# Adjacency blocks of a graph kernel: row marks and weighted rows made for four groups of edges at a time, and the per-group wait for a PSUM slot moved to SyncE

**Profiler page.** One profiled execution on the slowest core, in us unless ns is written; L12 is line 12 of the kernel. 1 busy time (PEld: TensorE's weight loads), 2 busy tenths in 40 slices (PEclk: granted clock), 3 DMA queues, 4 the chain that ended last, 5 costly groups with the idle time before them and its releaser, 6 DMA issues. The chain is left out here.

```text
span 1902.7 us, 24568 instructions
## 1 busy us (share of the span) xinstructions
PE 1714.4 (90%) x7453; PEld 1076.4 (57%) x7454; DVE 955.8 (50%) x2835; ACT 349.1 (18%) x766; POOL 487.8 (26%) x454
## 2 busy tenths in 40 slices
PE   7299898995888887799899997899999999999998
PEld 3044335463555555544444455777677677677675
DVE  8944765476999999988666657100000000000002
ACT  0111111121111111001211134122122122122123
POOL 4777777773000000080111100400000000034005
PEclk9999899998878888899999998999999999999999
DMA  8000750013000000020400043747205500520003
GB/s 246 2 2 2 249 168 18 24 24 77 1 1 1 1 1 1 1 56 1 155 1 1 0 177 128 227 185 284 107 17 193 198 17 17 198 71 17 22 17 119
DMA packets 76144, 143.82 MB, mean 76 GB/s; under 512 B 21669, under 2 KB 23333, under 8 KB 71849
## 3 DMA queue, kind: packets, MB, share of 16 engines
q1 hardware_dynamic: 49415, 118.11, 18.1%
q0 software_dynamic: 18976, 10.95, 2.4%
q10 hardware_dynamic: 7682, 13.87, 2.1%
HBM read 107.45 MB, written 35.39 MB: 75 GB/s over the span
## 5 line engine op out<-in xcount | busy, mean ns | idle before, releaser
L2181 PEld LDWEIGHTS et_ps_h<-ex_turned,arena 128*128 128x128 f32 x3072 | 348.2, 193 | 15.4 <-issue 15.4
L2181 PE MATMUL et_ps_h<-ex_turned,arena 128*128 128x128 f32 x3072 | 348.5, 276 | 4.2 <-issue 4.2
L401 POOL DMA_INDIRECT sorted_edges<-fa_records,fa_edge_slot x313 | 317.0, 1013 | 123.3 <-issue 100.5
L2191 PE MATMUL et_ps_y<-arena,et_hidden_t 128*128 x768 | 337.5, 592 | 0.0
L2096 DVE TENSOR_SCALAR ex_turned<-et_ps_t,ex_ln_g,ex_ln_b 128x128 f32<-128x128 f32 x96 | 32.8, 403 | 582.3 <-PE et_ps_t L2163 582.3
L1203 PE MATMUL ad_ps<-ad_to,ad_row 128*128 128x320 f32 x352 | 168.9, 480 | 85.4 <-DVE ad_row L1168 63.3
L2191 PEld LDWEIGHTS et_ps_y<-arena,et_hidden_t 128*128 128x128 f32 x768 | 142.2, 190 | 160.7 <-issue 160.7
L1205 PE MATMUL ad_ps<-ad_to,ad_row 128*128 128x320 f32 x704 | 194.3, 364 | 0.0
L1168 DVE TENSOR_SCALAR ad_row<-iota,ad_edges 128x128 fp32r<-128x128 f32 x640 | 190.3, 337 | 0.0
L1203 PEld LDWEIGHTS ad_ps<-ad_to,ad_row 128*128 128x128 f32 x352 | 78.4, 223 | 173.5 <-issue 172.7
L1205 PEld LDWEIGHTS ad_ps<-ad_to,ad_row 128*128 128x128 f32 x704 | 148.4, 240 | 0.3
(11 more groups left out here) (434 smaller groups left out, 1863.6 us busy)
## 6 DMA issues: line engine op xcount, KB each, us to landing
arena<-L_ffn_W SPq DMA_DIRECT2D x16, 4096.0 KB, 19.0
slot_rows<-fa_zeros SPq DMA_DIRECT2D x1, 7424.0 KB, 28.0
slot_out<-fa_zeros SPq DMA_DIRECT2D x1, 7168.0 KB, 50.3
slot_out<-et_y ACTq DMA_DIRECT2D x24, 256.0 KB, 2.0
et_rows_in<-slot_rows ACTq DMA_DIRECT2D x24, 256.0 KB, 2.7
sorted_edges<-fa_records,fa_edge_slot POOLq DMA_INDIRECT x313
arena<-x SPq DMA_DIRECT2D x1, 2240.0 KB
neighbour<-fa_Wv SPq DMA_DIRECT2D x10, 224.0 KB
```

The costliest lines, as they stand in the source:

```text
L401: nc.gpsimd.indirect_dma_start(g.sorted_edges, bass.IndirectOffsetOnAxis(ap=self.edge_slot[0:rows, e:e + 1], axis=0), self.records[0:rows, ...
L2181: last = pe.matmul(ps_h[:, f % 2, i, :], x.weights[:, at:at + P], turned[:, k, :], start=(k == 0), stop=(k == KD - 1))
L2191: last = pe.matmul(ps_y[:], hidden_t[:, i, :], x.weights[:, bass.ds(buffer * (2 * HALF) + (HALF + i * D), D)], start=(i == 0), stop=(i == ...
```

**Old kernel.**

| what | value |
|---|---|
| median of 3 runs | 1902.93 us (1901.85 to 1903.29) |
| profiled execution, its own time / its span | 1904.47 us / 1902.7 us |
| first work of VectorE for the stage (L1165), last matmul of the stage | 450.23 us, about 807.4 us |
| VectorE busy from 600 to 650 us | 50.00 us of 50.00, 200 instructions |
| TensorE in the same stretch | 38.96 us of 50.00, granted clock 0.86 |
| granted clock from 500 to 600 us | 0.80 |
| TensorE waits from 455 to 806 us: for VectorE L1168 / for its own issue / for ScalarE L1176 | 47.1 / 11.6 / 4.1 us |
| L1165, x320 | 375 ns mean duration |
| L1166, x320 | 280 ns |
| L1168, x640 | 337 ns |
| VectorE tensor_tensor, 125x512 f32, most lines | 678 to 708 ns |

**Task.**

```python
edge_index = jnp.stack([src, dst])
xn = _layernorm(x, axis=-1)
x = x + _L0_gnn_ref(xn, src, dst, deg, ...) + _L0_mix_ref(xn[None], ...)[0]
...
x = x + _L1_gnn_ref(xn, edge_index, edge_weight, ...) + _L1_mix_ref(xn[None], ...)[0]

# inside _L0_gnn_ref: every edge counts one
neigh_sum = jax.ops.segment_sum(x[edge_src], edge_dst, num_segments=n)
# inside _L1_gnn_ref: every edge has its weight
agg = jax.ops.segment_sum(h[src_f] * norm[:, None], dst_f, num_segments=n) + b_conv
```

**Modification.** VectorE makes row marks for four groups (a quad) in one tensor_tensor comparison of 128x512, with the position field spread over 128 elements by a stride of zero, and each of the two weighted rows for the quad in one tensor_tensor product of those marks with a spread weight field. The one-hots stay one tensor_scalar per group. Eight buffers of one group become three of four groups. A semaphore `marked` tells that marks and one-hots are there, `made` that the weighted rows are. SyncE reads the quads' registers as well, waits for `freed` group by group and raises `allowed`, which TensorE waits for against a constant; six quads are let through before SyncE issues the loads of the stage, the others behind them. TensorE still reads the register for the slot.

```diff
--- before.py
+++ after.py
@@ -1114,27 +1114,44 @@
 def adjacency(nc, A, g, x, arena):
 
 
-    BUFS = 8
+    BUFS, GATED = 3, 6
     with ExitStack() as stack:
         m = Memory(nc, stack, "ad_")
         edges = m.sb("edges", [P, SLOTS_PER_P, FIELDS])
-        to = m.sb("to", [P, BUFS, ONE_HOT], F32R)
-        row = m.sb("row", [P, BUFS, 1 + PARTS, P], F32R)
+        to = m.sb("to", [P, BUFS, QUAD, ONE_HOT], F32R)
+        row = m.sb("row", [P, BUFS, 1 + PARTS, QUAD, P], F32R)
         ps = m.psum("ps", [P, RING, 2, 512])
         totals = arena[:, 0:2 * T * DST].rearrange("p (m b n) -> p m b n", m=2, b=T)
         weights = totals[:, 0]
-        loaded, made, used, freed, moved, looped, arrived = (m.sem(n) for n in (
-            "loaded", "made", "used", "freed", "moved", "looped", "arrived"))
+        loaded, marked, made, used, freed, allowed, moved, looped, arrived = (m.sem(n) for n in (
+            "loaded", "marked", "made", "used", "freed", "allowed", "moved", "looped", "arrived"))
         block = stack.enter_context(nc.Block(no_gpsimd_drain=True))
 
-        def field(t, f):
-
-            return g.first_edges[:, t, f:f + 1] if t < FIRST else edges[:, t, f:f + 1]
+        def field(j, f):
+
+            part = (g.first_edges if j * QUAD < FIRST else edges)[:, j * QUAD:(j + 1) * QUAD, f]
+            return part.unsqueeze(2).broadcast_to([P, QUAD, P])
+
+        def digit(engine, quad, u):
+            return engine.snap((quad >> (u * DIGIT)) & ((1 << DIGIT) - 1))
+
+        def load_quad(engine, j):
+            return engine.value_load(g.group_quads[0:1, j:j + 1], min_val=1, max_val=(1 << QUAD * DIGIT) - 1)
 
         @block.sync
         def _(sp):
             sorted_edges = g.sorted_edges.rearrange("(p s) f -> p s f", p=P)
             sp.dma_start(edges[:, FIRST:], sorted_edges[:, FIRST:]).then_inc(loaded, 16)
+
+            def gate(quads):
+
+                for j in quads:
+                    quad = load_quad(sp, j)
+                    for u in range(QUAD):
+                        sp.wait_ge(freed, digit(sp, quad, u))
+                        sp.sem_inc(allowed, 1)
+
+            gate(range(GATED))
             sp.wait_ge(loaded, 16)
             for cut in ROW_CUTS:
                 sp.dma_start(g.xn[cut], g.neighbour.rearrange("(t p) d -> p t d", p=NT)[cut]).then_inc(arrived, 16)
@@ -1142,6 +1159,7 @@
             load_row(sp, arena[:, late:late + D], A["L0_gnn_gamma"], arrived)
             sp.dma_start(arena[0:EXPERTS_0, late + 2 * D:late + 3 * D], A["L0_ffn_Wg"]).then_inc(arrived, 16)
             sp.dma_start(x.gate_b[:], A["L0_ffn_bg"].rearrange("(e a) -> e a", a=1)).then_inc(arrived, 16)
+            gate(range(GATED, NG // QUAD))
             sp.wait_ge(arrived, 80)
 
         @block.gpsimd
@@ -1156,16 +1174,23 @@
         def _(dve):
             v = nc.vector
             dve.wait_ge(g.first_loaded, 16)
-            for t in range(NG):
-                u = t % BUFS
-                if t == FIRST:
+            for j in range(NG // QUAD):
+                u = j % BUFS
+                if j * QUAD == FIRST:
                     dve.wait_ge(loaded, 16)
-                if t >= BUFS:
-                    dve.wait_ge(used, t - BUFS + 2)
-                v.tensor_scalar(to[:, u, :], g.iota[:], field(t, 1), None, ALU.is_equal)
-                v.tensor_scalar(row[:, u, 0, :], g.iota[:, 0:P], field(t, 0), None, ALU.is_equal)
+                if j >= BUFS:
+                    dve.wait_ge(used, (j - BUFS + 1) * QUAD + 1)
+                rows = [row[:, u, n] for n in range(1 + PARTS)]
+                numbers = g.iota[:, 0:P].unsqueeze(1).broadcast_to([P, QUAD, P])
+                v.tensor_tensor(rows[0], numbers, field(j, 0), ALU.is_equal).then_inc(marked, 1)
+                for i in range(QUAD):
+                    t = j * QUAD + i
+                    own = (g.first_edges if t < FIRST else edges)[:, t, 1:2]
+                    last = v.tensor_scalar(to[:, u, i], g.iota[:], own, None, ALU.is_equal)
+                last.then_inc(marked, 1)
+                dve.wait_ge(marked, 2 * j + 1)
                 for n in range(PARTS):
-                    last = v.tensor_scalar(row[:, u, 1 + n, :], g.iota[:, 0:P], field(t, 0), field(t, 2 + n), ALU.is_equal, ALU.mult)
+                    last = v.tensor_tensor(rows[1 + n], rows[0].bitcast(F32), field(j, 2 + n), ALU.mult)
                 last.then_inc(made, 1)
 
         @block.scalar
@@ -1195,20 +1220,23 @@
         def _(pe):
             pe.sem_inc(used, 1)
 
-            def product(t, bucket):
-                u, slot = t % BUFS, bucket & (RING - 1)
+            def product(j, u, slot):
+                at = j % BUFS
                 ps_w, ps_c = (ps[:, bass.ds(slot, 1), i, 0:ONE_HOT].squeeze(1) for i in range(2))
-                pe.wait_ge(freed, bucket)
-                pe.wait_ge(made, t + 1)
-                pe.matmul(ps_c, row[:, u, 0, :], to[:, u, :], start=False, stop=False, skip_group_check=True)
+                pe.wait_ge(allowed, j * QUAD + u + 1)
+                if u == 0:
+                    pe.wait_ge(marked, 2 * j + 2)
+                pe.matmul(ps_c, row[:, at, 0, u, :], to[:, at, u, :], start=False, stop=False, skip_group_check=True)
+                if u == 0:
+                    pe.wait_ge(made, j + 1)
                 for n in range(PARTS):
-                    last = pe.matmul(ps_w, row[:, u, 1 + n, :], to[:, u, :], start=False, stop=False, skip_group_check=True)
+                    last = pe.matmul(ps_w, row[:, at, 1 + n, u, :], to[:, at, u, :], start=False, stop=False, skip_group_check=True)
                 last.then_inc(used, 1)
 
             for j in range(NG // QUAD):
-                quad = pe.value_load(g.group_quads[0:1, j:j + 1], min_val=1, max_val=(1 << QUAD * DIGIT) - 1)
+                quad = load_quad(pe, j)
                 for u in range(QUAD):
-                    product(QUAD * j + u, pe.snap((quad >> (u * DIGIT)) & ((1 << DIGIT) - 1)))
+                    product(j, u, pe.snap((quad >> (u * DIGIT)) & (RING - 1)))
 
 
 FT = DFF // P
```

**Outcome.** The kernel now needs 4.7% less time.

The changed kernel takes 1813.12 us (1811.22 to 1814.24), the kernel before 1902.39 us beside it: ratio 0.953, 95% interval 0.9513 to 0.9546, so 89 us less. The forecast was 1820 us, within 1807 to 1848.

What follows compares the result with a forecast made beforehand. VectorE was taken to bound the adjacency stage: 1903 - 87 (shorter quads) + 2 (end of stage) + 2 (TensorE's clock) = 1820 us, 8 times in 10 within 1807 to 1848.

Steps and rivals of the forecast that it cites:

- The bound: Adjacency stage: VectorE has no gap and sets the time, 352 groups at 1.01 us taking the stage's 357 us.
- The price of the long operation: VectorE's 512-element tensor_tensor: next start after 0.60 us, so 3.03 us a quad, 87 us less; at 0.69 some 20 more.
- The spread fields: Fields read by VectorE's tensor_tensor, spread over 128 elements: should cost nothing by themselves.
- The tail: End of the stage: TensorE has nearly four groups left after the last quad is made, about 2 us more.
- The clock: TensorE at low clock (granted 0.80) needs 3.5 us a quad against VectorE's 3.03; buffers partly level it, 2 us more.
- The wait on SyncE: Register waits move to idle SyncE; if its work exceeds 4.02 us a quad, slower: 4.2 gives about 1919 us, chance 0.03.

**Why the prediction was right.**

The main cause, shown: VectorE set the pace of the stage before and sets it after, without a gap in either, and it needs 3.00 us for four groups instead of 4.02. With only the twelve short operations a quad (four groups of edges) put back, and all else of the change kept, the kernel took 1909.1 us beside 1906.3 us of the kernel before: the whole 89 us hang on them.

Point by point:

- The bound. The forecast took VectorE's time as the stage's time. It was: VectorE's work for the stage fell from 356.1 to 264.8 us and the stage from 358.8 to 268.7 us.
- The price of the long operation. It was forecast as 0.60 to 0.61 us between starts, read in another stage, rather than the 0.69 us of its duration. The starts are 0.60 us apart. With the duration the forecast would have been 1841 us, 28 us too high. The Trainium skill, VectorE: DVE Perf Modes, § The perf-mode tier table, puts a 32-bit tensor_tensor at one element a cycle and tensor_scalar at two, by which the change looks like a loss per element. The traces agree (1.04 ns an element against (0.30 - 0.19) / 192 = 0.57 ns), and still the change gains, because a start costs too: four short marks take 0.78 us and the long one 0.60. By the same distances a start costs a one-scalar tensor_scalar about 0.12 us (0.19 - 128 x 0.00057) and a tensor_tensor about 0.07 us, an estimate from these traces. The Trainium skill, VectorE: DVE Perf Modes, § The TRN2 errata, has a reason of this kind, a fixed cost for each instruction.
- The spread fields "should cost nothing". With 32 bits they don't: 0.60 us here with a step of zero, and 0.60 us without one in the attention stage. With 16-bit data they do: 0.61 us with an innermost step of zero, 0.35 us with the groups innermost.
- Where the 1.02 us a quad come from. Cut into twelve short tensor_tensor the kernel took 53 us more than the changed one and 3.61 us a quad. So 0.61 us are the length, and 0.41 us are the kind of operation: a tensor_scalar with two scalars from memory and two operations costs 0.26 us, a tensor_tensor of the same 128 elements 0.20. With the marks alone put back it took 16 us more, so by subtraction the weighted rows bring 73 us. The forecast had the sum right without this division.
- The tail. Forecast 2 us more behind VectorE's last row; measured 1.1 us (2.73 to 3.83 us). TensorE is done with the last quad 2.15 us after VectorE's last row (713.43 to 715.58 us), but in the kernel before it also had a group left, 1.06 us (806.33 to 807.39 us), which the forecast of 2 us did not take off.
- The clock. This step was wrong. It took the granted clock of the kernel before (0.80) over to the changed one, so that TensorE would be slower than VectorE for a good part of the time, and put 2 us on it. At the lower level TensorE would indeed be slower: its first groups followed each other by 0.80 us (452.51, 453.31, 454.11 us), 3.2 us a quad and a register load beside it. But in the changed kernel the granted clock is 1.00 (2.4 GHz) from 460 us on, and VectorE never waits. With two buffers instead of three the time stays at 0.9547 of the kernel before, beside 0.953, so there was nothing to level out. Only the first groups ran at the lower of the two levels, until about 454.6 us.
- The wait on SyncE. The forecast gave it no gain and named its price as the way to a slower kernel. Alone on the kernel before it gives a ratio of 1.0002 (0.9991 to 1.0013), and taken back from the changed one 0.9534, beside 0.953 with it. It is off the path in both. It does make TensorE quicker, from 0.55 us a group within a quad to 0.45 to 0.48, which would pay once VectorE is no longer what holds.

The 7 us between forecast and measurement are the 91.3 us in the place of 87 (over the whole stage VectorE took 4.05 us a quad before and 3.01 after, not 4.02 and 3.03), and the tail and clock at 1.1 us in the place of 4. All these misses lie on the same side and within the stated range. Only the clock term had its mechanism wrong, and at 2 us it weighed little.

**What to carry to other kernels.**

Where an engine has no gap, count for it the distance between starts and not the duration, and split that into a part for each start and a part for each element; an operation with half the rate can win when it replaces four. Four 128-element operations made into one of 512 saved 0.20 us, and a tensor_tensor in the place of a tensor_scalar with two scalars and two operations saved 0.06 us each time; whether the scalar or the second operation costs it, no run tells. Before taking more from the engine that holds, find what stands behind it: with one weighted row of 0.60 us a quad left out on VectorE only 41.5 of 53 us came off, since TensorE needed 2.49 us a quad. And do not carry the granted clock over from the kernel before: when the work came faster it was 1.00 in the place of 0.80 to 0.86. The next gains here were 16-bit rows laid out so that no operand has an innermost step of zero, with one register load for three quads: 1738.9 us, 0.9143 of the kernel before.

**What the runs showed of the hardware beyond what was expected.**

- TensorE's granted clock over 550 to 650 us was 0.80 to 0.86 at 4.02 us a quad, both by single groups and by quads, and 1.00 in the runs with shorter quads (3.61, 3.2, 3.0, 2.7, 2.5 and 2.15 us). At 3.61 us it was not steady: 1.00 from 460 to 650 us, then 0.90 and 0.93 from 650 to 700 and from 700 to 750 us, with the same work.
- A GpSimd tensor_tensor of 1.13 us beside the one-hots stretched four of them from 1.19 to 1.97 us. In the changed kernel the same is seen in small: where GpSimd's addition to the diagonal falls on the one-hots the four last 1.46 instead of 1.26 us; it has ten such additions. The other way round it can be far worse: with the long operations cut into twelve short tensor_tensor a quad, one GpSimd addition of 125x125 lasted 200.83 us by the profile, where it takes 0.40 to 0.78 us beside twelve short tensor_scalar.
- A register load between two quads adds 0.57 us to TensorE's time (1.12 us from group to group with it, 0.55 us at a boundary without it), though it needs no result of TensorE. In the trace it is a TENSOR_LOAD of 0.30 us with register operations of 0.15 and 0.02 us behind it. The Trainium skill, DMA: Bandwidth & Descriptors, § Latency and other measured facts, gives tensor_load a floor of about 600 ns; the load by itself is shorter here, and the measurement decides.
- Loading a 128x128 stationary matrix takes 188 ns in 32 bits, 113 ns in 16 bits read with a step of four elements, and 96 ns in 16 bits read with a step of one. It made no time here, as the groups followed each other by 0.45 us in 32 bits and in 16 bits with the step of four.
